# Phase A: the FFN block sums, splits and their waits moved one place earlier; phase B: two transposes ahead of a product

## The chip, the cores and the metric

One core of a Trainium2 chip runs the whole program. The metric is the device time of one execution in microseconds (us). The engines are TensorE (PE: matmuls, and PEld: its weight loads), VectorE (DVE), ScalarE (ACT), GpSimd (POOL) and SyncE (SP), which here only issues transfers. Each runs its own stream in order; they meet at semaphores.

## The reference, cut to what matters

```
# x: 128 batches of 64 x 1024; id[b] in 0..15
z    = einsum('bct,bcd->bdt', x, Wc[id])              # mixing along the 64 rows
q, k, v = split(z @ Wqkv + bqkv)                      # 3 x 256
x1   = x + softmax(q k' / 16) v @ Wo + bo
y    = einsum('bsi,boi->bso', x1, W2[id])             # 1024 x 1024, chosen by id
route = argmax(softmax(y @ gate_w' + gate_b))         # one of 4 ranks 8, 16, 32, 64
out  = x1 + y @ W' + b + (y @ A[:r]') @ B[:, :r]'     # r by the route
```

## The kernel before, in words

Products are made in float16 with two parts a number: a "hi" part that ScalarE casts and a "lo" part, the rest, that VectorE subtracts. A product is three matmuls (hi hi, hi lo, lo hi).

**Phase A** (attention) handles pairs of batches. A round `i` of 16 has four steps `q` = 0 to 3 (`a_step` on each engine); `u = q // 2` is the half of the round, a group of four batches. In a step TensorE interleaves the chain of the attention of its pair (the q/k product, the scores, the transpose of the probabilities, u, o) with the z product of the next pair (`zz(0, 1)` to `zz(7)`) and output products of the group before (`oo`). VectorE has in its stream: `unit_lo` of a first piece (the split of the W2 weights), `block_sums`, four `qkl`, `mix_lo`, a residual `oo(0)`, the row minimum that begins the softmax, and so on, last the two `ol` and `block_lo`. TensorE's scores wait for `qkl`.

Beside the attention, phase A prepares W, the FFN weights. For each round SyncE loads one block of four 128 x 128 tiles into `wst` (`load_block`, L428). `block_sums` (L1002 to L1008) makes four sums of them for a Strassen-like scheme of seven products; `block_hi` and `block_lo` split the tiles and the sums into hi and lo parts, and `store_block` puts all into `wk`. Before the change the work of a block stands at q = 1 (first two sums; the split of three tiles) and q = 2 (last two sums; the split of the four sums), and the splits are the last things of a step.

SyncE's stream is written out by hand in `body`. It stores a finished group (`store_x1`, which waits on `s_res` for the group's last residual, made by VectorE near the end of a step), stores the block, loads the next block, and then goes on with weight units, the next x and mixing matrices (`load_mix`). The block of round i + 1 is so issued when the last residual of round i is done, at the change from step 3 to step 0.

**Phase B** has 16 rounds of four steps too. In a step TensorE makes y in four sets (`cond_set`, L1519 and L1521) and the gate product. Each step with j = 0 then runs `ffn` of the group before: products S2, S1, S3, S4, A22 (L1564 to L1566) and the LoRA products. VectorE computes the routing (`gating`) in the same step: its part 1 after y set 0, its part 2 after y set 1; L1308 is its last instruction, and gives `mhl`. `transposes` (L1543) turns `mhl`, ScalarE's `middle_copy` (L895) brings it to `mT`, and the LoRA products use it. Before the change `ffn` has the transposes between the S2 and the S1 product (in the last call, `tail`, after S1).

Of the kernel before, what the change touches and what calls it, by code (L numbers as in the profile page):

```python
# [77 lines left out]
def build(nc, NB, x_in, ids_in, wc_in, wqkv_in, wo_in, w2_in, w_in, ag_in, bl_in, bias_in, gb_in, out, x1, ws, wk):  # L78
# [11 lines left out]
    with ctx:  # L90
# [282 lines left out]
        def _(sp):  # L373
# [24 lines left out]
            def store_x1(i, u):  # L398

                wait(sp, s_res, i, 16, 8 * (u + 1))  # L400
                sp.sem_inc(s_turn_sp, 1)
                sp.dma_start(x1[bass.ds(4 * (2 * i + u), 4), :, :].rearrange("b p n -> p b n"),
                             group_cols(2 * i + u).rearrange("p (b n) -> p b n", b=4)).then_inc(s_st[u], 16)
# [11 lines left out]
            def unit_turn(i, q, load=True):  # L415

                wait(sp, s_wul, i, 4 * NPC, NPC * (q - 1))
                sp.sem_inc(s_turn_sp, 1)
                if q < 2:
                    store_unit(i - 1, q + 2)  # L420
                else:
                    store_unit(i, q - 2)
                if load:
                    load_unit(i, q)

            def load_block(i):

                sp.dma_start(wst, w_in[bass.ds(i, 1), :, :].rearrange("a p n -> (a p) n")).then_inc(s_wb, 16)  # L428
# [42 lines left out]
            def body(i, first=False, last=False):  # L471
                for u in range(2):
                    if not last:

                        wait(sp, s_st[u], i, 16, 0)
                        sp.sem_inc(s_turn_sp, 1)
                        wait(sp, s_x[u], i, 16, 16)
                        sp.sem_inc(s_turn_sp, 1)
                        load_x(i + 1, u)
                    for j in range(2):  # L480
                        q = 2 * u + j
                        if not (last and q >= 2):
                            load_mix(i, q + 2)
                    here = (i, 2) if u == 0 else (i + 1, 0)
                    late_units = last and u == 1
                    unit_turn(*here, load=not late_units)
                    if u == 1:
                        store_x1(i, 0)
                    elif not first:
                        store_x1(i - 1, 1)  # L490
                    if u == 1:
                        store_block(i)
                        if not last:
                            load_block(i + 1)
                    unit_turn(here[0], here[1] + 1, load=not late_units)

            body(0, first=True)
# [214 lines left out]
        def _(act):  # L712
# [76 lines left out]
            def a_step(i, q, last=False):  # L789
                u, j = q // 2, q % 2  # L790
                before = group_before(i, u)

                def oo(n):
                    if before:
                        out_chunks(*before, out_share(q, n, last))
                    elif n % 2 == 1:
                        chunk_hi(K + 2 * q + n // 2)

                end = last and q == 3
                if end:  # L800
                    oo(0)
                else:
                    unit_hi(i, q, (0,))
                    oo(0)
                wait(act, s_qk, i, 4, q + 1)
                for c in range(4):
                    e = nc.scalar.activation(qkh[:, c, :], qk_block(q % 2, c), Iden, bias=biasq[:, c:c + 1])
                    if c % 2 == 1:
                        e.then_inc(s_qkh, 1)
                if not end:  # L810
                    mix_hi(i, q + 1)
                unit_hi(i, q, (0,) if end else (1, 2))
                if end:
                    oo(1)
                wait(act, s_sm, i, 4, q + 1)
                nc.scalar.activation(ex[:, :], sm[:, :], ACT.Exp, bias=soft[:, 0:1], scale=-1.0,
                                     accum_out=soft[:, 1:2]).then_inc(s_e, 1)
                if end:
                    oo(2)
                else:  # L820
                    unit_hi(i, q, (3,))
                if not (last and q >= 2):
                    x_hi(i, q + 2)
                wait(act, s_t, i, 4, q + 1)
                nc.scalar.copy(pth[:, :], chps[:, 0:P]).then_inc(s_pth, 1)
                if end:
                    unit_hi(i, q, (1, 2))
                if end:
                    oo(3)
                else:  # L830
                    oo(1)
                    oo(2)
                wait(act, s_u, i, 4, q + 1)
                nc.scalar.activation(uh[:, :], chps[:, 0:P], Copy, scale=SU / (SC * SP)).then_inc(s_uh, 1)
                if end:
                    unit_hi(i, q, (3,))
                else:
                    oo(3)
                    z_hi(i, q + 1)
                wait(act, s_o, i, 4, q + 1)  # L840
                for c in range(2):
                    e = nc.scalar.activation(oh[:, u, c, j * P:(j + 1) * P], chps[:, c * P:(c + 1) * P], Iden,
                                             bias=biasq[:, 4 + c:5 + c])
                e.then_inc(s_oh, 1)
                block_hi(i, q)
                if isinstance(i, int) and i == 0 and q >= 2:
                    chunk_hi(K + 2 + q)
                    if q == 3:
                        lora_hi()
# [95 lines left out]
        def _(dve):  # L945
# [49 lines left out]
            def block_sums(i, q):  # L995

                a11, a12, a22, a21 = (wst[:, n * P:(n + 1) * P] for n in range(4))
                s1, s2, s3, s4 = (wtm[:, n * P:(n + 1) * P] for n in range(4))
                if q == 1:
                    wait(dve, s_wb, i, 16, 16)  # L1000
                    wait(dve, s_wpl, i, 2, 0)
                    v.tensor_tensor(s1, a21, a22, ALU.add).then_inc(s_wpa, 1)  # L1002
                    v.tensor_tensor(s3, a11, a21, ALU.subtract).then_inc(s_wpa, 1)
                elif q == 2:
                    wait(dve, s_wpa, i, 4, 1)
                    v.tensor_tensor(s2, s1, a11, ALU.subtract).then_inc(s_wpa, 1)
                    wait(dve, s_wpa, i, 4, 3)
                    v.tensor_tensor(s4, a12, s2, ALU.subtract).then_inc(s_wpa, 1)  # L1008
# [116 lines left out]
            def a_step(i, q, last=False):  # L1125
                u, j = q // 2, q % 2
# [22 lines left out]
                else:  # L1149
                    mix_lo(i, q + 1)  # L1150
                oo(1 if end else 0)

                wait(dve, s_s, i, 4, q + 1)
                dve.sem_inc(s_turn_dve, 1)
# [36 lines left out]
                                               scalar=biasq[:, 4 + c:5 + c], in1=oh[:, u, c, j * P:(j + 1) * P],  # L1191
                                               op0=ALU.add, op1=ALU.subtract)
                e.then_inc(s_ol, 1)
                block_lo(i, q)
                if isinstance(i, int) and i == 0 and q >= 2:
                    chunk_lo(K + 2 + q)
                    if q == 2:
# [161 lines left out]
        def _(pe):  # L1359
# [233 lines left out]
            def ffn(i, u, tail=False):  # L1593
                wait(pe, s_u1, i, 2, u + 1)
                product(i, u, S2, T2, yps).then_inc(s_f, 1)
                if not tail:
                    transposes(i, u)
                product(i, u, S1, T1, xps, stop=False)
                if tail:
                    transposes(i, u)  # L1600
                lora(i, u, 1, *bl[1], xps).then_inc(s_f, 1)
                summed(i, u, 2)
                product(i, u, S3, T3, yps).then_inc(s_f, 1)
                summed(i, u, 5)
                product(i, u, S4, B22, xps, stop=False)
                lora(i, u, 1, *bd, xps).then_inc(s_f, 1)
                lora(i, u, 0, *bl[0], zsum).then_inc(s_f, 1)
                summed(i, u, 6)
                product(i, u, A22, T4, yps, stop=False)
                lora(i, u, 0, *bl[1], yps).then_inc(s_f, 1)  # L1610

            def b_step(i, q, first=False):
                u, j = q // 2, q % 2
                pi, pu = (i, 0) if u == 1 else (i - 1, 1)
                before = not (first and u == 0)
                need = pe.value_load(order[0:1, bass.ds(NEED + 4 * i + q, 1)], min_val=1, max_val=NLOAD)
                wait(pe, s_xl, i, 4, NP + q + 1)
                cond_set(i, q, 0, need)
                if q > 0:
                    gate(i, q - 1)  # L1620
                elif not first:
                    gate(i - 1, 3)
                for t in range(1, TS):
                    cond_set(i, q, t, need)
                if j == 1:
                    ffn_early(i, u)
                elif before:
                    ffn(pi, pu)

            def b_body(i, first=False):  # L1630
# [56 lines left out]
```

## Time and profile before

| | |
|---|---|
| median of 3 runs | 2239.45 us (2238.85 to 2242.82) |
| profiled execution | 2238.85 us, its span 2237.2 us |
| TensorE busy | 2184.9 us (98%) |
| VectorE busy | 1479.5 us (66%) |
| ScalarE busy | 1088.9 us (49%) |
| phase A | to about 820 us |
| phase B | from about 830 us |

Busy times are of one profiled execution. A transfer's landing time is counted from the start of its issue. TensorE's granted clock is 1.00 at 2.4 GHz and 0.50 at 1.2 GHz.

### The profile page before, as it was taken

How to read it: one execution, taken by the hardware profiler on the slowest of the kernel's cores; microseconds unless marked ns; L12 is line 12 of the kernel's file. 1: busy time of each engine (PE TensorE's matmuls, PEld its weight loads, DVE VectorE, ACT ScalarE, POOL GpSimd, SP SyncE). 2: the span in 40 equal slices, each digit the busy share in tenths (PEclk: the TensorE clock that was granted, in tenths of full speed). 3: DMA queues.
4: the chain of work that ended last, by engine and by line, in shares of the span. 5: the costliest groups of instructions: out<-in, count | busy, mean ns of one | idle time of the engine just before them, and what ended most of it. 6: DMA issues, size and time to landing. Idle time of an engine off the chain costs nothing.

```text
span 2237.2 us, 90288 instructions
## 1 busy us (share of the span) xinstructions
PE 2184.9 (98%) x35930; PEld 1946.6 (87%) x35930; DVE 1479.5 (66%) x3748; ACT 1088.9 (49%) x2770; POOL 61.2 (3%) x128
## 2 busy tenths in 40 slices
PE   7999999999999989999999999999999999999998
PEld 4666666666666669999999999999999999999998
DVE  7888888888888855555555555555555555555555
ACT  6777777777777753422332333234224323332332
POOL 4000000000000000000000000000000000000000
PEclk9999999999999999999999999999999999999999
DMA  8678787878778784313133233123313314331303
GB/s 294 243 267 302 266 299 280 294 276 294 269 273 290 263 313 189 116 41 134 59 115 115 73 121 115 47 70 115 115 59 134 115 40 153 115 115 59 115 22 115
DMA packets 137162, 374.19 MB, mean 167 GB/s; under 512 B 38464, under 2 KB 54976, under 8 KB 106944
## 3 DMA queue, kind: packets, MB, share of 16 engines
q1 hardware_dynamic: 126784, 297.68, 37.0%
q0 software_dynamic: 10112, 72.36, 8.7%
q8 instruction: 241, 3.95, 0.7%
q14 instruction: 25, 0.20, 0.0%
HBM read 228.43 MB, written 141.56 MB: 165 GB/s over the span
## 4 chain that ended last, share of the span: by engine, by line
PE 75%; SPq 8%; DMA 6%; DVE 5%; issue 4%; ACT 2%; DVEq 0%; ACTq 0%
PE bank L1519 21%; PE bank L1521 11%; PE bank L1564 9%; PE bank L1565 9%; PE bank L1566 9%; PE bank L1409 8%; DMA over<-wc_in 5%; SPq L386 2%; PE bank L1366 1%; PE bank L1534 1%; PE bank L1579 1%; PE bank L1580 1%; SPq L389 1%; PE bank L1368 1%; PE bank L1367 1%
## 5 line engine op out<-in xcount | busy, mean ns | idle before, releaser
L1519 PE MATMUL bank<-xs,w 128*128 128x128 f16 x8192 | 626.4, 219 | 2.3 <-DVE xs L1036 2.3
L1409 PE MATMUL bank<-w,xs 128*128 128x512 f16 (+1 forms) x3072 | 555.2, 328 | 2.2 <-DVE w L1049 2.1
L1519 PEld LDWEIGHTS bank<-xs,w 128*128 128x128 f16 x8192 | 476.7, 98 | 2.7 <-issue 2.5
L1409 PEld LDWEIGHTS bank<-w,xs 128*128 128x128 f16 x3072 | 290.7, 99 | 163.6 <-issue 3.0
L1521 PE MATMUL bank<-xs,w 128*128 128x64 f16 x8192 | 406.7, 193 | 0.1
L1564 PE MATMUL bank<-y,wf 128*128 128x128 f16 x2048 | 349.6, 220 | 2.0 <-ACT us L901 2.0
L874 ACT ACTIVATE over<-bank 128x256 f32<-128x256 f32 x256 | 95.9, 375 | 523.7 <-PE bank L1521 523.7
L1565 PE MATMUL bank<-y,wf 128*128 128x128 f16 x2048 | 349.5, 220 | 0.0
L1566 PE MATMUL bank<-y,wf 128*128 128x128 f16 x2048 | 349.5, 219 | 0.0
L1521 PEld LDWEIGHTS bank<-xs,w 128*128 128x128 f16 x8192 | 336.7, 98 | 0.3 <-issue 0.3
L876 ACT CAST y<-over 128x256 f16<-128x256 f32 x256 | 103.7, 405 | 283.1 <-DVE over L1224 283.1
L777 ACT ACTIVATE xr<-xr,bias (+1 forms) x512 | 227.5, 500 | 0.1
L1224 DVE SCALAR_TENSOR_TENSOR over<-bank,over 128x256 f32<-128x256 f32 x256 | 107.7, 421 | 165.8 <-ACT over L874 165.8
L1036 DVE SCALAR_TENSOR_TENSOR xs<-xr,xs 128x512 f16<-128x512 f16 (+1 forms) x256 | 170.5, 687 | 64.7 <-ACT xs L719 60.6
L1564 PEld LDWEIGHTS bank<-y,wf 128*128 128x128 f16 x2048 | 201.0, 98 | 2.1 <-ACT us L901 2.1
L1566 PEld LDWEIGHTS bank<-y,wf 128*128 128x128 f16 x2048 | 201.0, 98 | 0.0
L1565 PEld LDWEIGHTS bank<-y,wf 128*128 128x128 f16 x2048 | 200.9, 98 | 0.0
L1086 DVE SCALAR_TENSOR_TENSOR xr<-bank,xr 128x512 f32 (+1 forms) x160 | 110.7, 692 | 126.8 <-PE bank L1580 119.7
L1227 DVE TENSOR_TENSOR y<-over,y 128x256 f16<-128x256 f32 x256 | 109.0, 426 | 120.6 <-ACT y L876 120.6
L991 DVE SCALAR_TENSOR_TENSOR wf<-stage,wf 128x512 f16<-128x512 f32 x256 | 170.2, 685 | 16.8 <-ACT wf L746 16.8
L1565 PE MATMUL bank<-y,stage 128*128 128x128 f16 x1024 | 173.2, 219 | 0.0
L1566 PE MATMUL bank<-y,stage 128*128 128x128 f16 x1024 | 173.2, 219 | 0.0
(185 smaller groups left out, 4054.9 us busy)
## 6 DMA issues: line engine op xcount, KB each, us to landing
w<-ws POOLq DMA_DIRECT2D x68, 1024.0 KB, 6.6
stage<-w_in SPq DMA_DIRECT2D x64, 1024.0 KB, 8.1
ws<-wf SPq DMA_DIRECT2D x64, 1024.0 KB, 6.8
xr<-x_in SPq DMA_DIRECT2D x31, 1024.0 KB, 9.1
x<-xr SPq DMA_DIRECT2D x31, 1024.0 KB, 4.4
xr<-x SPq DMA_DIRECT2D x124, 256.0 KB, 3.8
out<-xr SPq DMA_DIRECT2D x124, 256.0 KB, 2.4
wk<-y SPq DMA_DIRECT2D x16, 448.0 KB, 5.5
```

The source lines that it names most:

```text
L777: nc.scalar.activation(ring, ring, Iden, bias=bias[:, b0 + m:b0 + m + 1]).then_inc(s_ft, 1)
L991: v.scalar_tensor_tensor(out=split_w[:, q % 2, 1, lo:hi], in0=stage[:, q % 2, lo:hi], scalar=SW, in1=split_w[:, q % 2, 0, lo:hi], op0=ALU. ...
L1036: e = v.scalar_tensor_tensor(out=split_view(q, b, 1), in0=batch_view(i, q, b), scalar=SX, in1=split_view(q, b, 0), op0=ALU.mult, op1=ALU.s ...
L1086: v.scalar_tensor_tensor(out=to, in0=bank_n[:, :].rearrange("p (b n) -> p b n", b=2), scalar=1.0 / (SX * SW), in1=to, op0=ALU.mult, op1=AL ...
L1224: v.scalar_tensor_tensor(out=y_sum(q % 2, t), in0=src[:, :, 0, :], scalar=1.0 / SW, in1=tt[:, t % 2, :, :], op0=ALU.mult, op1=ALU.add).the ...
L1227: v.tensor_tensor(y_half(q % 2, t, 1), y_sum(q % 2, t), y_half(q % 2, t, 0), ALU.subtract).then_inc(s_yl, 1)
L1409: e = mm(zps[q % 2][h][:, 0:hi - lo], lhs, rhs[:, k, lo:hi], start=(k == 0 and lhs is a and rhs is wq_h), stop=(k == K - 1 and lhs is b))
L1519: mm(both, hi[:, k, c], x_k, start=(k == 0), stop=False)
L1521: e = mm(y_m[:, at], lo[:, k, c], x_pair[:, k, at], start=False, stop=(k == K - 1))
L1564: mm(to, hi, yh, start=(m == 0 and k == 0), stop=False)
L1565: mm(to, hi, yl, start=False, stop=False)
L1566: e = mm(to, lo, yh, start=False, stop=(stop and m == 3 and k == 3))
```

## The change: what it does

Three edits. On SyncE two adjacent conditions in `body` are merged. In phase A `block_hi` and `block_lo` go from the end of the step to its first half (ScalarE: ahead of the wait for the q/k product; VectorE: behind the residual `oo(0)`, ahead of the wait for the scores), and `block_sums` runs at q = 0 and 1 where it ran at q = 1 and 2; its first half waits for the block's load (`s_wb`). In phase B the transposes stand ahead of `ffn`, that is ahead of the S2 product and of its wait on `s_u1`; the tail keeps its order.

```diff
@@ sync: body
                     if u == 1:
                         store_x1(i, 0)
-                    elif not first:
-                        store_x1(i - 1, 1)
-                    if u == 1:
                         store_block(i)
                         if not last:
                             load_block(i + 1)
+                    elif not first:
+                        store_x1(i - 1, 1)
@@ scalar: a_step
                     unit_hi(i, q, (0,))
                     oo(0)
+                block_hi(i, q)
                 wait(act, s_qk, i, 4, q + 1)
...
                 e.then_inc(s_oh, 1)
-                block_hi(i, q)
@@ vector: block_sums
-                if q == 1:
+                if q == 0:
                     wait(dve, s_wb, i, 16, 16)
                     wait(dve, s_wpl, i, 2, 0)
...
-                elif q == 2:
+                elif q == 1:
                     wait(dve, s_wpa, i, 4, 1)
@@ vector: a_step
                 oo(1 if end else 0)
+                block_lo(i, q)
 
                 wait(dve, s_s, i, 4, q + 1)
...
                 e.then_inc(s_ol, 1)
-                block_lo(i, q)
@@ tensor: ffn
                 product(i, u, S2, T2, yps).then_inc(s_f, 1)
-                if not tail:
-                    transposes(i, u)
                 product(i, u, S1, T1, xps, stop=False)
@@ tensor: b_step
                 elif before:
+                    transposes(pi, pu)
                     ffn(pi, pu)
```

## Rows read from the trace of the kernel before

**Rows 1.** Windows of the two phases: us, then busy us of each engine, clock, DMA.
```profile
178.00:770.00 592.00, 577.98 (x5016) 405.10 (x5014) 506.07 (x1328) 457.15 (x1180) 1.60 (x3) 1.00 0.79 285
830.00:2180.00 1350.00, 1349.82 (x28181) 1349.61 (x28179) 757.68 (x1880) 456.02 (x1151) 29.68 (x56) 1.00 0.28 99
```

**Rows 2.** TensorE's timeline: first matmul of the q/k product, four steps (start, length).
```profile
425.29 0.19 PE L1451 MATMUL bank<-over 128*128 128x64 f16 x1
...
437.13 0.19 PE L1451 MATMUL bank<-over 128*128 128x64 f16 x1
...
450.04 0.19 PE L1451 MATMUL bank<-over 128*128 128x64 f16 x1
...
462.10 0.19 PE L1451 MATMUL bank<-over 128*128 128x64 f16 x1
```

**Rows 3.** Waits of 425 to 474 us, then one of 20 to 80 (total, times, longest).
```profile
ACT over L725 <- DMA over<-wc_in: 1.9, 2, 1.6
...
PEld bank L1366 <- DVE over L1143: 1.1, 2, 0.8
...
PE bank L1387 <- POOL wf L634: 1.9, 1, 1.9
```

**Rows 4.** VectorE's timeline, at the start and in the round from 425 us.
```profile
24.80 1.13 DVE L1143 SCALAR_TENSOR_TENSOR over<-bank,biasq,over 128x128 f16<-128x128 f32 x4 [0.33 <-ACT over L807]
...
425.81 0.68 DVE L991 SCALAR_TENSOR_TENSOR wf<-stage,wf 128x512 f16<-128x512 f32 x1
426.62 1.13 DVE L1143 SCALAR_TENSOR_TENSOR over<-bank,biasq,over 128x128 f16<-128x128 f32 x4
...
430.30 0.29 DVE L1163 TENSOR_SCALAR over<-over,soft 128x128 f32<-128x128 f32 x1
...
439.26 0.28 DVE L1002 TENSOR_TENSOR y<-y 128x128 f32<-128x128 f32 x1
...
439.66 1.12 DVE L1143 SCALAR_TENSOR_TENSOR over<-bank,biasq,over 128x128 f16<-128x128 f32 x4
```

**Rows 5.** SyncE's timeline: first block load; x1 store and block load near 425.
```profile
21.58 0.45 SPq L428 DMA_DIRECT2D y<-w_in  x1
...
425.78 0.41 SPq L402 DMA_DIRECT2D x<-xr  x1
...
427.09 1.28 SPq L428 DMA_DIRECT2D y<-w_in  x1
```

**Rows 6.** Landing of the block loads (L428) of 427 us and of 21 us.
```profile
DMA to landing us min/median/max: 5.5/5.5/5.5
...
DMA to landing us min/median/max: 12.3/12.3/12.3
```

**Rows 7.** TensorE's timeline: scores, transpose in step 0; scores in step 1.
```profile
25.98 0.23 PE L1366 MATMUL bank<-over 128*128 128x128 f16 x1
...
428.37 0.22 PE L1366 MATMUL bank<-over 128*128 128x128 f16 x1
...
431.31 0.27 PE L1467 MATMUL bank<-ident,over 128*128 128x128 f32 x1
...
440.84 0.23 PE L1366 MATMUL bank<-over 128*128 128x128 f16 x1 [0.48 <-DVE over L1143]
```

**Rows 8.** Windows at a gap of TensorE and behind it, columns as in rows 1.
```profile
821.00:823.00 2.00, 0.00 (x0) 0.00 (x0) 1.63 (x3) 0.00 (x0) 0.53 (x1) 1.00 1.14 424
824.00:828.00 4.00, 4.00 (x60) 4.00 (x57) 0.00 (x0) 0.24 (x1) 0.00 (x0) 0.57 1.07 400
```

**Rows 9.** Lines of block_hi and block_lo: ns min/median/max, first and last start.
```profile
L754 ACT ACTIVATE y<-y x16: 530/531/533, 47.8 to 789.9; 128x384 f16<-128x384 f32 x16
...
L1014 DVE SCALAR_TENSOR_TENSOR y<-y x16: 548/549/551, 49.3 to 791.2; 128x384 f16<-128x384 f32 x16
```

**Rows 10.** Timeline of phase B: VectorE's end of gating, TensorE's first S2 matmul.
```profile
908.57 0.29 DVE L1308 TENSOR_TENSOR mhl<-mf,mhl 128x128 f16<-128x128 f32 x1
...
908.62 0.22 PE L1564 MATMUL bank<-y,wf 128*128 128x128 f16 x1
```

## The prediction

> **What bounds the kernel.** I read the busy times by stage first. In the 592 us of the steady first phase TensorE is busy for 577.98 us, and in 1350 us of the second phase for all but 0.2 us [rows 1]; VectorE has 86% in the first and 56% in the second. So TensorE's own stream sets the end in both phases: work taken off the other engines buys almost nothing, and every gap that a wait opens in TensorE's stream is paid in full. Then I read one round of phase A (four steps; the one that begins near 425 us) on SyncE's queue, VectorE and TensorE, because the change moves waits there; then what the clock did after gaps; then the one spot of phase B that the change touches.
>
> The start of the q/k product marks each step on TensorE: 425.29, 437.13, 450.04, 462.10 [rows 2]. Step 0 takes 11.84 us, step 1 12.91, step 2 12.06. A step with nothing to wait for is thus 11.84 us, and steps 1 and 2 lose 1.07 + 0.22 = 1.29 us together. The waits of the round say to what: ScalarE waited for the mixing matrices, and the scores waited for VectorE's qkl, twice, 1.1 us [rows 3].
>
> **The SyncE hunk.** Both orders are the same once the two conditions are written out: for u = 1 store_x1(i, 0), store_block, load_block; otherwise store_x1(i - 1, 1). It moves no instruction. Cost 0, and this decides the next part: the load of the block is not issued any earlier.
>
> **block_sums one step earlier (q = 0 and 1).** This is the costly part. In the round shown VectorE ends its first unit_lo at 425.81 + 0.68 = 426.49, and starts qkl at 426.62 [rows 4]; SyncE issues the block's load only at 427.09, behind the x1 store, and it lands 5.5 us later, at 432.59 [rows 5, 6]. The new wait for s_wb stands at 426.5 at the head of VectorE's queue. It can't pass earlier, because store_x1(i - 1, 0), ahead of the load on SyncE, waits for the last residual of the step just ended. Behind the waiting instruction stand the two sums, the four qkl, mix_lo, the residual and the row minimum. The two sums take 439.66 - 439.26 = 0.40 us from start to start; from the first qkl to TensorE's first scores matmul it was 440.84 - 439.66 = 1.18 us where TensorE waited for it [rows 4, 7]. The scores of step 0 therefore start at 432.59 + 0.40 + 1.18 = 434.17 and not at 428.37 [rows 7]: TensorE stands for 5.80 us. It has spent its cover (z of chunks 2 and 3, one output product) before that point, and in order it cannot go on to the later z products. There are 15 such rounds (i = 1 to 15): 87.0 us.
>
> The Trainium skill (DMA: Bandwidth & Descriptors, section Anatomy of one DMA) fits a DMA of the GpSimd path as about 2.0 us plus bytes over 436 GB/s. For 256 KB that would be an estimated 2.6 us; the rows have 5.5 for this load, which is on SyncE's queue behind two stores [rows 5, 6]. By the page the stall would be 2.9 us shorter and the sum some 43 us lower. The measurement decides here.
>
> **The clock after the stall.** TensorE's granted clock fell in this trace only after gaps. It stood idle from 821 to 823 us, and over 824 to 828 the clock averaged 0.57 of full speed, that is 1.2 GHz for most of it: (1 - 0.57) x 4 = 1.7 us of full-speed work lost [rows 8]. The shortfall was 1.5 to 1.7 us in three more places like it. All four gaps were about 2 us or longer; a wait of 2.0 us near 417 us brought no fall. A gap of 5.8 us, almost three times as long, should bring one each time. But part of the low stretch may then lie inside the gap, where it costs nothing. Bounds: 0 (all in the gap) and 1.7 us (all behind it); I take 1.2, nearer to the row, as the low stretches shown began only when work had come back. 15 x 1.2 = 18.0 us.
>
> The Trainium skill (TensorE: Matmul & The Clock Gate, section What's actually happening) has the half rate as the default that only activity lifts; by it no stall of this length goes free, and the trace agrees (0.57).
>
> **What the stall gives back.** TensorE's 1.29 us in steps 1 and 2 come from transfers that SyncE starts relative to VectorE's last residual, ahead of the stall, and from block work in front of qkl. They keep their place while VectorE and TensorE come 5.8 us later, so the waits for them vanish: -1.29 x 15 = -19.4 us. Bounds: 0.5 and 1.3.
>
> **block_hi and block_lo earlier.** The same instructions, none added. block_hi (0.53 us [rows 9]) now stands ahead of ScalarE's qkh in its own step, where it stood ahead of the next step's. block_lo (0.55 us [rows 9]) now stands between qkl and the row minimum. In step 0 the transpose starts 431.31 - 428.37 = 2.94 us after the scores, and its operand is ready at 430.30 + 0.29 = 430.59 [rows 4, 7], 0.7 us of cover. So 0, with up to 0.3 us a step in two steps if it is used up by block_hi too; without any cover 0.55. On the other side, step 2 loses its block_lo and sums ahead of qkl, which I have counted above.
>
> **Round 0.** The first block is issued at 21.58 us and lands 12.3 us later [rows 5, 6], at 33.88. VectorE started qkl at 24.80, and the scores started at 25.98 [rows 4, 7]. New: 33.88 + 0.40 + 1.18 = 35.46, 9.5 us later. In before TensorE later stood 1.9 us for GpSimd's sorting [rows 3], which gets done in this time, and about as much for a late mixing matrix in the next step; with 1.2 us for the clock I take +6 (bounds 3 and 10).
>
> **Transposes ahead of the S2 product in phase B.** They need the last step of the gating. VectorE ends it at 908.57 + 0.29 = 908.86, while TensorE starts the S2 product at 908.62 [rows 10]. Until now that product was the cover: the transposes came 2.68 us later. Ahead of it they wait, 0.24 us plus about 0.05 from VectorE's end to TensorE's start. Over the 31 calls the end of gating lies 0.06 us before the product once (the first) and 0.23 to 0.36 us behind it in the other 30, mean 0.31. So 30 x 0.36 = 10.8 us; bounds 0.2 and 0.5 each. Nothing is won: mT is wanted only by the LoRA products, and in the steady state nobody waited for it. What was hidden stays hidden. The tail keeps its order.
>
> **Sum**, from the profiled execution's own 2238.85 us (span 2237.2; 0.6 us under the median of 2239.45): + 87.0 + 18.0 - 19.4 + 6 + 10.8 = 2341.3 us.
>
> **Rivals.**
> (a) *No stall, a gain*: if the block were there when VectorE asks (the load were landed before 426.5), only the relief of steps 1 and 2 and the cost of phase B would be left: 2238.85 - 15 x 1.29 + 10.8 = 2230 us. It decides below some 5 us between SyncE's release and landing sooner than now; the load is issued 0.5 us after the wait begins, which speaks against it. 3 in 100.
> (b) *A shorter stall*: the load lands sooner because what runs beside it has moved. At 2.9 us less: 2298 us. Against it: the stores ahead of it are released by the same residual, and the landing was 5.5 us in nearly every round. 6 in 100.
> (c) *The moves of block_lo and the clock at their dear ends*: 0.6 us a round more for block_lo and block_hi, 1.7 for the clock, 0.5 given back: 2341 + 9 + 7.5 + 12 = 2370, and with the stall breeding later waits above that. 10 in 100.
> (d) *Phase B's transposes wait for nothing*, as gating is earlier than I read it: 2330 us; within the range.
> The forecast with (d): 81 in 100.
>
> **Range.** The low end of the terms is 15 x (5.6 + 0.3 - 1.3) + 3 + 6 = 78, the high end 15 x (6.0 + 1.7 - 0.6 + 0.3) + 10 + 15 = 136: 2317 to 2375. I widen the low side a little towards (b): 2310 to 2374. About 0.2% (4.5 us) is what a measurement of this kernel can tell. Faster by more than that: 3 in 100 (case a); within it 1 in 100; slower 96.
>
> **What would show it.** In the changed trace: VectorE's waits name the block's load ahead of the first block sum, 15 times about 6 us and once about 9; TensorE's idle time before the scores rises by about the same, in step 0 alone; the granted clock shows some 16 more falls; ScalarE's waits for the mixing matrices in step 1 are gone; a round takes about 54.8 instead of 49.1 us; in phase B some 30 gaps of 0.3 us ahead of the transposes, about 11 us longer from first to last. It would be wrong if the load landed much sooner, if the clock stayed low for more than one stretch after each stall, or if later steps made up more than 1.3 us a round.

## The result, and the profile after

| | kernel before | changed kernel |
|---|---|---|
| median | 2239.15 us (2237.32 to 2242.82) | 2348.81 us (2348.33 to 2350.0) |
| profiled span | 2237.2 us | 2346.6 us |
| TensorE busy | 2184.9 us (98%) | 2209.0 us (94%) |
| mean granted clock | 0.997 | 0.978 |

The ratio is 1.0489, 95% interval 1.047 to 1.0506: 4.9% slower. The forecast was 2341.3, its range 2310 to 2374. In the changed kernel most line numbers lie one lower than before: the block sums are L1001 to L1007, qkl L1142, the scores L1365, the transposes L1542.

The windows of the first phase again, columns as in [rows 1]: TensorE is busy for 522.07 us of 592, not 577.98, and at a clock of 0.95.

```profile
178.00:770.00 592.00, 522.07 (x4403) 365.30 (x4401) 444.38 (x1162) 399.21 (x1037) 1.59 (x3) 0.95 0.70 254
```

The waits of the whole changed kernel (engine, line, what for; us in total, times, longest):

```profile
PEld bank L1365 <- DVE over L1142: 101.8, 18, 9.7
DVE y L1001 <- DMA y<-w_in: 101.0, 16, 9.3
PE bank L1365 <- DVE over L1142: 96.6, 18, 9.3
...
ACT over L724 <- DMA over<-wc_in: 22.3, 14, 4.3
...
PEld bank L1542 <- DVE mhl L1307: 9.5, 29, 0.5
...
PE bank L1542 <- DVE mhl L1307: 6.1, 29, 0.3
```

Two kinds are new: VectorE's first block sum waits 16 times for the block's load, 101.0 us in all, and 29 times in phase B the transposes wait for the gating. The scores' wait for qkl, behind the first of them, was 20.6 us in 34 waits before and is 101.8 in 18. ScalarE's waits for mixing matrices have fallen from 42.7 us in 30 to 22.3 in 14. Its waits for weight units have almost gone too. The waits of the kernel before, then of the changed one:

```profile
ACT wf L746 <- DMA stage<-w_in: 25.2, 16, 2.2
...
ACT wf L745 <- DMA stage<-w_in: 1.7, 2, 0.9
```

One round, first on VectorE (start, length; in brackets the idle time ahead and what ended it). It answers to [rows 4]:

```profile
532.46 0.68 DVE L990 SCALAR_TENSOR_TENSOR wf<-stage,wf 128x512 f16<-128x512 f32 x1
539.38 0.29 DVE L1001 TENSOR_TENSOR y<-y 128x128 f32<-128x128 f32 x1 [6.25 <-DMA y<-w_in]
539.59 0.28 DVE L1002 TENSOR_TENSOR y<-y 128x128 f32<-128x128 f32 x1
539.79 1.12 DVE L1142 SCALAR_TENSOR_TENSOR over<-bank,biasq,over 128x128 f16<-128x128 f32 x4
```

SyncE in the same round, as in [rows 5]. The block's load is issued at 533.74, 0.6 us after VectorE has begun to wait, and lands 5.5 us later:

```profile
532.42 0.41 SPq L402 DMA_DIRECT2D x<-xr  x1
533.16 0.40 SPq L434 DMA_DIRECT2D wk<-y  x1
533.74 1.29 SPq L428 DMA_DIRECT2D y<-w_in  x1
```

TensorE's scores, and the starts of its q/k products from this round to the next, as in [rows 7] and [rows 2]. Step 0 takes 551.51 - 531.94 = 19.57 us, the three others 11.83, 11.83 and 11.84:

```profile
540.97 0.29 PE L1365 MATMUL bank<-over 128*128 128x128 f16 x1 [5.79 <-DVE over L1142]
...
531.94 0.19 PE L1450 MATMUL bank<-over 128*128 128x64 f16 x1
...
551.51 0.19 PE L1450 MATMUL bank<-over 128*128 128x64 f16 x1
...
563.34 0.19 PE L1450 MATMUL bank<-over 128*128 128x64 f16 x1
...
575.17 0.19 PE L1450 MATMUL bank<-over 128*128 128x64 f16 x1
...
587.01 0.19 PE L1450 MATMUL bank<-over 128*128 128x64 f16 x1
```

The clock of this round on TensorE, in windows of 1 us (length, busy us, clock, DMA share, GB/s). It falls while the engine stands, and is still low for almost 4 us after the scores have begun at 540.97:

```profile
536.00:537.00 1.00, 0.00 (x0) 1.00 0.96 287
537.00:538.00 1.00, 0.00 (x0) 0.89 0.92 200
538.00:539.00 1.00, 0.00 (x0) 0.50 1.16 443
...
541.00:542.00 1.00, 1.00 (x7) 0.50 0.90 328
...
543.00:544.00 1.00, 1.00 (x5) 0.50 1.07 434
544.00:545.00 1.00, 1.00 (x6) 0.70 0.94 393
545.00:546.00 1.00, 1.00 (x10) 1.00 0.98 418
```

The whole difference, from the starts of all 64 q/k products of both traces and from the transposes. The "first S2 product" is the place just ahead of it, where the first transposes stand in the changed kernel:

| place | us |
|---|---|
| round 0 | +6.2 |
| step 0 of rounds 1 to 15 | +114.3 |
| step 1 of rounds 1 to 15 | -16.7 |
| step 2 of rounds 1 to 14 | -3.2 |
| step 3 of rounds 1 to 14 | +0.1 |
| step 2 of round 15 | -3.8 |
| from the last q/k product to the first S2 product | +2.5 |
| from there to the last transposes | +10.0 |
| sum (the spans differ by 109.4) | +109.4 |

### The profile page after: what moved, and what is told of

It reads as the page before. It is cut to its first block, busy times and chain, and to the rows that moved or that the text cites. A ratio compares the mean times of both kernels' runs of the same rounds, so it can differ in the third digit from the quotient of the medians.

```text
span 2346.6 us, 90302 instructions
## 1 busy us (share of the span) xinstructions
PE 2209.0 (94%) x35930; PEld 1961.0 (84%) x35930; DVE 1479.2 (63%) x3748; ACT 1085.1 (46%) x2770; POOL 61.0 (3%) x128
## 4 chain that ended last, share of the span: by engine, by line
PE 54%; DVE 14%; issue 9%; ACT 8%; DMA 8%; SPq 5%; ACTq 1%; DVEq 1%
PE bank L1408 17%; PE bank L1563 6%; PE bank L1565 6%; PE bank L1564 6%; PE bank L1518 4%; DMA y<-w_in 4%; ACT xr L776 3%; PE bank L1365 3%; PE bank L1367 3%; PE bank L1366 3%; ACT y L875 2%; DVE over L1223 2%; PE bank L1520 2%; DMA xr<-x 2%; SPq L521 1%
## 5 line engine op out<-in xcount | busy, mean ns | idle before, releaser
L1408 PE MATMUL bank<-w,xs 128*128 128x512 f16 (+1 forms) x3072 | 576.3, 336 | 2.2 <-DVE w L1048 2.1
L1408 PEld LDWEIGHTS bank<-w,xs 128*128 128x128 f16 x3072 | 297.7, 101 | 176.9 <-issue 21.5
L1563 PE MATMUL bank<-y,stage 128*128 128x128 f16 x1024 | 173.2, 219 | 0.0
L1565 PE MATMUL bank<-y,stage 128*128 128x128 f16 x1024 | 173.2, 219 | 0.0
L1564 PE MATMUL bank<-y,stage 128*128 128x128 f16 x1024 | 173.2, 219 | 0.0
```

The lines of the kernel that those rows point to most:

```text
L1408: e = mm(zps[q % 2][h][:, 0:hi - lo], lhs, rhs[:, k, lo:hi], start=(k == 0 and lhs is a and rhs is wq_h), stop=(k == K - 1 and lhs is b))
L1563: mm(to, hi, yh, start=(m == 0 and k == 0), stop=False)
L1564: mm(to, hi, yl, start=False, stop=False)
L1565: e = mm(to, lo, yh, start=False, stop=(stop and m == 3 and k == 3))
```

## The experiments

Each is compared with the kernel before on the same chip (its medians there: 2240.27 us for experiments 1 to 4, 2239.33 for 5 to 8 and 2237.39 for 9 to 11). Where a text below gives a distance from the changed kernel, it is from its 2348.81 us, which was not measured again in these groups; the kernel before moved by 2.9 us between them, so such a distance is uncertain by about as much.

**1. The sums back at q = 1 and 2.**

```diff
-                if q == 0:
+                if q == 1:
...
-                elif q == 1:
+                elif q == 2:
```

> The changed kernel with block_sums back at q = 1 and 2; all else of the change stays. Theory (the wait for the block's load in step 0 is the whole loss of phase A): the 15 stalls of 5.9 us, the clock falls behind them and the 6 us of round 0 go, and with them the relief of steps 1 and 2; what is left is the 10 us of the transposes and up to 0.8 us a round, as block_hi of step 2 now stands ahead of qkh and must wait for the sums of the same step: 2250 to 2262 us. Rival (it is the earlier block_hi and block_lo that cost): it stays above 2320 us.

Measured: 2261.28 us, ratio 1.0097 (1.0081 to 1.0112). No step 0 of rounds 1 to 15 is longer than 12.8 us. The earlier place of block_hi and block_lo is thus not what cost; without the earlier sums it costs a little: step 1 takes about 13.4 us and step 2 12.88, where the kernel before has about 12.9 and 12.06.

**2. The transposes alone.** The kernel before with the edit of phase B.

> The kernel before with the edit of phase B alone (transposes ahead of the S2 product). Theory: a gap of about 0.3 us ahead of 29 or 30 of the 31 calls, 2249 us, 10 us above the kernel before. Rival (phase B got longer in the changed kernel because its W2 loads fell otherwise after the longer phase A, and the transposes are covered): 2239 us, no difference.

Measured: 2250.98 us, ratio 1.0057 (1.0041 to 1.0074), 10.7 us. In the changed kernel one such place reads, TensorE's timeline of phase B:

```profile
1008.56 0.28 PE L1542 MATMUL bank<-ident,mhl 128*128 128x128 f16 x2 [0.34 <-DVE mhl L1307]
```

**3. The stall filled with work that nobody uses.** In the changed kernel, with 48 matmuls more a round (`FILL` is 48); the reference's part of the work is whole.

```diff
+                wait(pe, s_ol, i, 4, q)
+                if q == 0:
+                    for n in range(FILL):
+                        mm(chps[:, 2 * P:4 * P], wq_h[:, 0, 0:P], wq_h[:, n % K, 0:2 * P],
+                           start=(n == 0), stop=(n == FILL - 1))
                 wait(pe, s_qkl, i, 4, q + 1)
-                wait(pe, s_ol, i, 4, q)
```

> The changed kernel, with 48 more matmuls of 256 columns (5.2 us at full clock) into an unused half of a bank in step 0 of each round, just ahead of the wait for qkl; their result is used by nothing. They fill the gap and lengthen nothing if the wait is longer than they are. Theory (the 1.75 us a round beyond the 5.95 us of later scores are the half clock): the clock does not fall, 15 x 1.75 = 26 us go, 2322 us. Rival (they are VectorE's backlog after the stall): no change, 2349 us. Second rival (the matmuls hold the scores up): above 2349 us.

Measured: 2321.63 us, ratio 1.0367 (1.0353 to 1.0381), 27.2 us less than the changed kernel. TensorE's timeline of one round, and a window over the whole stall (columns as in [rows 1]). The scores still start 9.05 us after the q/k product, as in the changed kernel, but the clock is 1.00 over the whole window:

```profile
516.03 0.19 PE L1451 MATMUL bank<-over 128*128 128x64 f16 x1
...
519.10 5.40 PE L1463 MATMUL bank<-w 128*128 128x256 f16 x48
525.08 0.23 PE L1366 MATMUL bank<-over 128*128 128x128 f16 x1 [0.57 <-DVE over L1143]
...
533.85 0.19 PE L1451 MATMUL bank<-over 128*128 128x64 f16 x1
...
520.00:532.00 12.00, 11.43 (x101) 8.94 (x99) 7.51 (x22) 4.67 (x12) 0.00 (x0) 1.00 0.94 344
```

Step 0 takes 17.82 us here, in rounds 1 to 15 between 17.5 and 17.8: 11.84 plus the 5.98 us by which the scores are late (9.05 less 3.07), and nothing else. So what the changed kernel lost beyond the stall was the clock, and there is no backlog of VectorE. Round 0 is the exception: its longer wait is only half filled, 4.5 us of it stay idle and the clock still falls there.

**4. The block's load ahead of the x1 store.** In the changed kernel, transposes back.

```diff
-                        store_x1(i, 0)
                         store_block(i)
                         if not last:
                             load_block(i + 1)
+                        store_x1(i, 0)
```

> The changed kernel with the store of the block and the load of the next one issued ahead of the x1 store (and so ahead of its wait for the last residual of step 3), and the transposes back in their old place. The new order of the sums makes this legal, as the block is free after step 1. Theory (the wait for the load is the loss): no stall and no clock fall; and as the two issues no longer stand ahead of the x and mixing loads on SyncE, the waits of steps 1 and 2 (1.29 us a round) go too: 2220 us, below the kernel before. Rival (the mixing matrices are late by their own transfer time and not by SyncE's queue): steps 1 and 2 keep about 1 us, 2236 us. Second rival (the move of the sums costs by itself, not by the load): 2320 us or more.

Measured: 2232.11 us, ratio 0.9965 (0.9953 to 0.9977): faster than the kernel before, though by 8 and not 19 us. The wait in step 0 shrinks from 6.25 to 0.7 us (VectorE's timeline), but it is not gone: the load now lands 7.9 us after its issue. Round 0 still has its stall of 10 us, as its load isn't moved. Against the kernel before, round 0 is 6.4 us longer and step 0 of rounds 1 to 15 another 6.4 us in all; that is about what is missing.

```profile
523.52 0.29 DVE L1001 TENSOR_TENSOR y<-y 128x128 f32<-128x128 f32 x1 [0.70 <-DMA y<-w_in]
```

**5. The same swap on SyncE in the kernel before.**

> The kernel before, with the store of the block and the load of the next one issued ahead of the x1 store; nothing else. Its sums are at q = 1 and 2, so it never had the stall. Theory (in the kernel before, step 1 waits 1.1 us a round for mixing matrices because the two block issues stand ahead of their loads on SyncE): step 1 falls to 11.84 us or a little above, step 2 keeps its 0.2 us: 2224 to 2230 us. Rival (the matrices are late by their transfers): 2239 us, no difference, and then the early load's gain must come from the earlier place of the block work.

Measured: 2219.58 us, ratio 0.9915 (0.9902 to 0.9929), with experiment 11 the fastest kernel of this study. The q/k products of one round: the steps take 11.84, 11.83 and 12.06 us; step 1 has lost the 1.1 us of [rows 2] entirely.

```profile
509.25 0.19 PE L1450 MATMUL bank<-over 128*128 128x64 f16 x1
...
521.09 0.19 PE L1450 MATMUL bank<-over 128*128 128x64 f16 x1
...
532.92 0.19 PE L1450 MATMUL bank<-over 128*128 128x64 f16 x1
...
544.98 0.19 PE L1450 MATMUL bank<-over 128*128 128x64 f16 x1
```

The wait that ended latest ahead of the scores of step 1 was for a weight unit and not for a mixing matrix. In the kernel before, SyncE issues the unit's load at 429.82, behind the two issues for the block. It lands 8.1 us later, after step 1 has begun at 437.13, and ScalarE, VectorE's qkl and the scores come late behind it: 3.71 us after the q/k product and not 3.07, which is 0.64 of the 1.07 us that the step loses. The mixing matrix, with 1.59 us, delays only the transpose further on. ScalarE's timeline:

```profile
437.99 0.63 ACT L746 ACTIVATE wf<-stage 128x512 f16<-128x512 f32 x1 [1.47 <-DMA stage<-w_in]
...
441.64 0.42 ACT L725 ACTIVATE over<-over 128x256 f16<-128x256 f32 x1 [1.59 <-DMA over<-wc_in]
```

In experiment 5 the unit's load is issued 1.67 us after the q/k product of step 0 instead of 4.53. It takes 9.0 us to land, which is longer, and is still there before step 1 begins. Over the whole kernel ScalarE's waits for weight units fall from 25.2 to 4.4 us and those for mixing matrices from 42.7 to 28.7. So step 1 waited because two issues for the block stood on SyncE ahead of the weight unit's load and of the x and mixing loads. They can stand where SyncE waits for the last residual anyway.

**6. The changed kernel with the transposes back.**

> The changed kernel with the transposes back behind the S2 product. Theory: the gaps ahead of the transposes are independent of phase A, so it gains what the transposes alone cost the kernel before, 10 to 11 us: 2338 us. Rival (phase B's 10 us hang on the other edits): 2349 us.

Measured: 2336.95 us, ratio 1.0434 (1.042 to 1.0448): 11.9 us less than the changed kernel. With 10.7 us in experiment 2 the edit of phase B adds to the rest.

**7. The load half a round earlier, and the first block early.** In the changed kernel, transposes back.

```diff
             load_unit(0, 0)
+            load_block(0)
             load_x(0, 1)
...
-            load_block(0)
...
-                        store_x1(i, 0)
                         store_block(i)
-                        if not last:
-                            load_block(i + 1)
+                        store_x1(i, 0)
...
                     unit_turn(here[0], here[1] + 1, load=not late_units)
+                    if u == 0 and not last:
+                        wait(sp, s_wpl, i, 2, 1)
+                        load_block(i + 1)
```

> The changed order of the block work with the transposes back, and the block loaded a whole half round earlier: behind the last weight unit of u = 0, where SyncE only waits for the x1 store to land; the block's store stands ahead of the x1 store of u = 1; the first block is loaded ahead of x and the second weight unit. Theory: no wait for the block in any round, steps 0 to 2 at 11.84 us, and round 0 gains 6 us: 2220 us. Rival (the load now lies beside the x1 store and ahead of the x and mixing loads, and makes those of step 3 late): step 3 grows by 0.5 to 1 us, 2230 us.

Measured: 2223.48 us, ratio 0.9929 (0.9914 to 0.9943). No wait for the block is left, and steps 0 to 2 take 11.84 us from round 2 on. Step 3 of rounds 1, 3, 5 and 7 takes 15.8 to 17.2 us, where the kernel before had 13.3 to 16.2: a part of the rival. In each of these four steps the clock falls once, 1.7 us of full-speed work lost, where in the kernel before it fell in the first of them alone; the rest is 0.2 to 1.1 us a step.

**8. The changed kernel with the first block's load early.**

> The changed kernel with only the first block's load moved, ahead of x of the second group and the second weight unit. Theory (round 0 lost 6 us to the wait for the first block): 4 to 6 us less, 2343 to 2345 us; rounds 1 to 15 as they were. Rival (the loss of round 0 is made up anyway, as its later steps wait for other loads): 2349 us.

Measured: 2341.71 us, ratio 1.0453 (1.0437 to 1.0469), 7.1 us less than the changed kernel and below the 2343 that was expected at least. By the traces round 0 is 8.6 us shorter than in the changed kernel: the 6.2 us that it had lost are back, and 2.4 us more, as its steps 1 to 3 are shorter than in the kernel before.

**9. The earlier sums alone.** The kernel before with block_sums at q = 0 and 1.

> The kernel before with block_sums at q = 0 and 1 and nothing else. Theory (this one edit is the loss of phase A): as the changed kernel without its transposes, 2337 us, step 0 at 19.1 to 20.2 us and steps 1 to 3 at 11.84. Rival (the earlier block_hi and block_lo add to the loss or take from it): off by more than 5 us from 2337.

Measured: 2340.01 us, ratio 1.0452 (1.0435 to 1.0469). The one edit gives the whole loss of phase A: it is 3 us above experiment 6, 4 us by the ratios, and the intervals overlap.

**10. The load ahead of the block's store.** In the changed kernel, both behind the x1 store.

```diff
                         store_x1(i, 0)
-                        store_block(i)
                         if not last:
+                            wait(sp, s_wpl, i, 2, 2)
                             load_block(i + 1)
+                        store_block(i)
```

> The changed kernel with the load of the next block issued ahead of the store of the block, both still behind the x1 store. The load is issued 0.6 us sooner and has 448 KB less ahead of it on its queue. Theory (the scores come later by exactly what the load is late): the stall of each round shrinks by 0.6 us if the landing time stays 5.5, by about 1.5 if the bytes ahead of it count: 2326 to 2340 us, step 0 shorter by the same amount in each of 15 rounds. Rival (the stall is set by something released with the load, such as the x1 store's landing): step 0 unchanged, 2349 us.

Measured: 2335.48 us, ratio 1.0432 (1.0415 to 1.0449). It is in the range, but not by the step that I had named. The scores start 7.6 us after the q/k product in every round, 1.4 us sooner; step 0 became shorter by 1.5 to 2.1 us only in rounds 4, 6, 7, 8 and 9, and by less than 0.1 in rounds 12 to 15. In these five rounds the low stretch of the clock was 3.4 us long, in the other ten of rounds 1 to 15 it was 6.8. TensorE's timeline of round 13, and windows from its scores on (columns as in [rows 1]):

```profile
738.92 0.19 PE L1451 MATMUL bank<-over 128*128 128x64 f16 x1
...
746.52 0.29 PE L1366 MATMUL bank<-over 128*128 128x128 f16 x1 [4.37 <-DVE over L1143]
...
758.01 0.19 PE L1451 MATMUL bank<-over 128*128 128x64 f16 x1
...
746.60:750.60 4.00, 4.00 (x17) 2.21 (x18) 3.05 (x9) 2.05 (x5) 0.00 (x0) 0.50 1.00 363
750.60:754.60 4.00, 4.00 (x27) 2.78 (x26) 1.60 (x4) 1.38 (x5) 0.00 (x0) 0.81 0.91 348
```

Behind the shorter stall TensorE runs at 0.50 for the whole 4 us and at 0.81 for 4 more: (1 - 0.50) x 4 + (1 - 0.81) x 4 = 2.8 us lost to the clock. In the same round of the changed kernel it lost 1.4, in these windows:

```profile
760.30:764.30 4.00, 4.00 (x22) 2.50 (x23) 3.12 (x9) 2.05 (x5) 0.00 (x0) 0.66 0.99 408
764.30:768.00 3.70, 3.70 (x32) 2.77 (x30) 2.53 (x6) 2.08 (x6) 0.00 (x0) 1.00 0.58 195
```

The 1.4 us won at the wait went back to the clock: step 0 takes 758.01 - 738.92 = 19.09 us, against 19.16.

**11. The load first, then the block's store, then the x1 store.** In the changed kernel, with the transposes back and the first block early.

```diff
-                        store_x1(i, 0)
-                        store_block(i)
                         if not last:
+                            wait(sp, s_wpl, i, 2, 2)
                             load_block(i + 1)
+                        store_block(i)
+                        store_x1(i, 0)
```

> The changed order of the block work, transposes back, first block loaded early; on SyncE the load of the next block first, then the block's store, then the x1 store. Against the version with the store first its load is issued 1 us sooner, which should take away the 0.6 us that step 0 still lost to it. Theory: steps 0 to 2 at 11.84 us, the rest as before: 2216 to 2220 us, at least as fast as the kernel before with the early load. Rival (the block's landing does not follow its place in the queue): step 0 keeps 0.6 us, 2226 us.

Measured: 2220.2 us, ratio 0.9919 (0.9903 to 0.9935). Steps 0 to 2 are at 11.84 us from round 2 on; step 3 of rounds 1, 3 and 5 at 15.7 to 16.4. It is as fast as experiment 5, whose only edit is a swap of a few lines on SyncE: the earlier sums and splits add nothing to that swap.

## Why the prediction came out as it did

**The stall.** 5.80 us forecast for each of 15 rounds; the scores started 9.02 us after the q/k product on average where they had started 3.14 (3.07 in all rounds but the first of them), so 5.88 us, 88 us in all where the sum had 87.0. The waiting instruction, its place in VectorE's queue and SyncE's order were as read. Experiment 9 gives it with the one edit, experiment 1 takes it away.

**The clock: the term that was mis-sized.** The term was 1.2 us a round, bounds 0 and 1.7. Step 0 has 114.3 us more, and 88 of it is the stall: 26 us, 1.7 a round, between 1.3 and 2.6, so some rounds lie above my upper bound. That bound rested on the falls in the trace of before [rows 8], each about 3.4 us long. With the longer gaps the low stretch was 6.8 us long in rounds 1 to 10 and 3.4 in rounds 11 to 15. I had reckoned that a part of it in the gap costs nothing, which is so (537.9 to 541.0 above), but not that the whole could double. "If the clock stayed low for more than one stretch" was one of the signs of being wrong that the prediction named, and in ten rounds the low time was twice the one it knew. Experiment 3 shows the term by itself: 27.2 us with the gap filled. With 26 for 18 in the sum the forecast would have been 2349. The Trainium skill (TensorE: Matmul & The Clock Gate, section What's actually happening) says that half rate is the default and activity lifts it; the trace agrees in that the clock came back only behind resumed work (0.70 in the window at 544 us, 1.00 at 545).

**The relief of steps 1 and 2: right in size, incomplete in the wait.** 19.4 us forecast, 16.7 + 3.2 = 19.9 measured. The prediction named the mixing matrices; the wait ahead of qkl and of the scores in step 1 was for the weight unit's load, and the matrices came behind it. Why the transfers were late I had left at SyncE's order; experiment 5 shows it to be two issues that could stand elsewhere, and turns the same 1.1 us a round into a gain.

**block_hi and block_lo at 0: right in the changed kernel**, whose steps 1 and 2 stand at 11.83 us. In experiment 1 block_hi waits for sums of its own step, and the two steps take 1.4 us more than in the kernel before.

**Round 0: right, with luck in its parts.** +6 forecast, +6.2 measured. The scores came 9.3 us later, as read, but the clock took 2.1 us of full-speed work and not 1.2, and the rest of the round gave more back. Experiment 8 takes the loss away, and some more.

**Phase B: right.** 10.8 us forecast from 30 gaps of 0.36; 10.0 measured over 29 gaps, 10.7 by experiment 2. Rival (d) is out; so are (a) and (b), as the load landed 5.5 us after its issue in the changed kernel too. Of (c) only the part of the clock was real.

**Left out of the sum.** The end of phase A. Step 2 of round 15 came out 3.8 us shorter, and the stretch from the last q/k product to the first S2 product took 2.5 us more. The two nearly cancel, which is luck. In the kernel before, a fall of the clock lay in that step; in the changed kernel the falls lie behind it.

**The price by the page.** The fit in the Trainium skill (DMA: Bandwidth & Descriptors, section Anatomy of one DMA), made for DMAs of GpSimd's path, would have put the landing at an estimated 2.6 us. In the runs this 256 KB load took 5.5 us behind two stores, 4.8 behind one (experiment 10), and 7.9 behind a weight unit's load and the block's store (experiment 4). The measurement decides.

**The range.** Its ends did not use the bounds that the terms had been given: 0.3 for the clock and not 0 at the low end, 0.6 for the relief and not 0.5 at the high end. With the stated bounds it would run from 2312 to 2376 before widening, which changes nothing here.

Not settled: why step 3 of rounds 1, 3, 5 and 7 is longer than in the other rounds in every kernel but that of experiment 1 (11.8 us there). In the kernel before, ScalarE waits there for a mixing matrix, 3.0 us in round 3 and 3.8 in round 7, and TensorE's transpose comes late behind it; what makes that matrix late in these rounds alone is open. Open too is why a longer and a shorter low stretch follow gaps of one length in different rounds.

## What to carry to other kernels

Before a wait is moved to an earlier place, look up when the transfer it waits for is issued, not only how long it takes: here its issue hung on an instruction of the same engine just ahead of the new wait, so the whole landing time stood bare. On a TensorE at 98% price a stall as its length plus the slow work behind it, and expect the second part to change when the first does. A queue that waits anyway is the place for issues that nobody is in a hurry for; here that swap alone gave 0.85%.

## What the runs showed of the hardware that was not expected

A stall cut by 1.4 us gave back between nothing and 2.1 us, because the clock's low stretch moved and was twice as long in some rounds and not in others (experiment 10: 2.8 us lost to the clock in round 13 instead of 1.4). And 5.4 us of matmuls whose result nobody reads, put into a stall of 5.8 us, made the kernel 27 us faster (experiment 3). The landing of one and the same 256 KB load had a median of 4.8 us in experiment 10, 5.5 in the changed kernel and 8.2 in experiment 7, which differ in where it stands in SyncE's order.
